# Second attention of a fused embedding model: mask and negated maximum by VectorE, slot orders rewritten

### What does this kernel compute?

```python
h = h + _L1_attn_ref(_layernorm(h, axis=-1), L1_attn_w_q, L1_attn_w_k, L1_attn_w_v, L1_attn_w_o)
...
    q = jnp.einsum('ntc,hdc->nhtd', x_q, w_q)
    k = jnp.einsum('ntc,hdc->nhtd', x_q, w_k)
    v = jnp.einsum('ntc,hdc->nhtd', x_q, w_v)
    a = jnp.einsum('nhtd,nhsd->nhts', q, k) / math.sqrt(q.shape[3])
    t = a.shape[2]
    causal_forbidden = jnp.arange(t)[:, None] < jnp.arange(t)[None, :]
    a = jnp.where(causal_forbidden[None, None], -jnp.inf, a)
    a = jax.nn.softmax(a, axis=3)
    y = jnp.einsum('nhts,nhsd->nthd', a, v).reshape(a.shape[0], t, -1)
    return y @ w_o
```

### What does the change do?

All of it acts where `twin` is false. The mask matmuls are no longer issued, and each score block starts its own accumulation. VectorE moves a duo's scores out of `psS` in one operation, times `exp_scale` plus the mask, to `E`; `masked_done` then allows the next duo into `psS`. The row maximum is taken from `E` and negated, and ScalarE uses it as the bias of the exponentials, whose factor is now the default. The four `rmax` tiles are one for each duo. `ORDER` and the slot orders of TensorE, ScalarE and VectorE are rewritten; among other things the exponentials of duo 3 now stand last in ScalarE's slot.

```diff
@@ -391,7 +391,7 @@
         E = [sb(name + f"E{k}", [P, 8, S], F32) for k in range(DUOS)]
     else:
         E = [room[:, k * 8 * S:(k + 1) * 8 * S].rearrange("p (h k) -> p h k", h=8) for k in range(DUOS)]
-    rmax = [sb(name + f"rmax{k}", [P, 8], F32) for k in range(2)]
+    rmax = [sb(name + f"rmax{k}", [P, 8], F32) for k in range(2 if twin else DUOS)]
     rsum = [sb(name + f"rsum{k}", [P, 8], F32) for k in range(DUOS)]
     rinv = [sb(name + f"rinv{k}", [P, 8], F32) for k in range(DUOS)]
     pT = [sb(name + f"pT{k}", [P, 8, S], F32) for k in range(2)]
@@ -406,6 +406,7 @@
 
     xn_done = sem(name + "xn_done")
     scores_done, max_done, sub_done, exp_done = (sem(name + n) for n in ("scores_done", "max_done", "sub_done", "exp_done"))
+    masked_done = None if twin else sem(name + "masked_done")
     inv_done, scaled, turned, pT_done = (sem(name + n) for n in ("inv_done", "scaled", "turned", "pT_done"))
     filled = [sem(name + f"filled{k}") for k in range(NBANK)]
     copied = [sem(name + f"copied{k}") for k in range(NBANK)]
@@ -423,8 +424,9 @@
                  ("qk", 3), ("proj", 1)]
         BACK = [("oT", 0), ("oT", 1), ("oT", 2), ("oT", 3), ("proj", 0), ("proj", 1)]
     else:
-        ORDER = [("v", 0), ("v", 1), ("v", 2), ("oT", 1), ("v", 3), ("xT", 0), ("xT", 1), ("proj", 0), ("qk", 0), ("qk", 1), ("oT", 2),
-                 ("qk", 2), ("qk", 3), ("oT", 3), ("qk", 4), ("qk", 5), ("proj", 1), ("qk", 6), ("qk", 7), ("oT", 0)]
+        ORDER = [("v", 0), ("v", 1), ("v", 2), ("oT", 1), ("v", 3), ("proj", 0), ("xT", 0), ("xT", 1), ("oT", 2),
+                 ("qk", 0), ("qk", 1), ("qk", 2), ("oT", 3), ("qk", 3), ("qk", 4), ("qk", 5), ("qk", 6), ("proj", 1),
+                 ("oT", 0), ("qk", 7)]
         BACK = [("oT", 1), ("oT", 2), ("oT", 3), ("proj", 0), ("proj", 1)]
 
     def listed(*stages):
@@ -506,8 +508,8 @@
                 if d == 0:
                     wait_copied(pe, (before(p), ("qk", QK_USES - 1) if p.first or not twin else ("proj", 1)))
                 if not (p.first and d == 0):
-                    pe.wait_ge(sub_done, p.val(DUOS, d))
-                for e in range(2):
+                    pe.wait_ge(sub_done if twin else masked_done, p.val(DUOS, d))
+                for e in range(2 if twin else 0):
                     pe.matmul(psS[0:S, 4 * e:4 * e + 4, 0:S], identb[0:S, 0:S], mask[0:S], start=True, stop=False,
                               skip_group_check=True)
                 high, low = qkT[p.p0 % 2]
@@ -517,7 +519,8 @@
                         for e in range(2):
                             tile, row = head_place(i, 2 * (d % 2) + e)
                             m = pe.matmul(psS[0:S, 4 * e + i, 0:S], a[row:row + ROW, tile, s], b[row:row + ROW, QT + tile, s],
-                                          start=False, stop=(i == 3 and n == len(passes) - 1), skip_group_check=True)
+                                          start=(n == 0 and not twin),
+                                          stop=(n == len(passes) - 1 and (i == 3 or not twin)), skip_group_check=True)
                 m.then_inc(scores_done, 1)
 
             def turn(p, d, back=False):
@@ -632,29 +635,29 @@
                 scores(p, 0)
                 shared(p, "v", 2)
                 shared(p, "oT", 1)
+                turn(p, 2, back=True)
                 shared(p, "v", 3)
                 scores(p, 1)
+                shared(p, "proj", 0)
                 shared(p, "xT", 0)
-                turn(p, 2, back=True)
                 shared(p, "xT", 1)
-                shared(p, "proj", 0)
+                scores(p, 2)
+                shared(p, "oT", 2)
+                turn(p, 3, back=True)
                 shared(p, "qk", 0)
                 shared(p, "qk", 1)
-                shared(p, "oT", 2)
-                turn(p, 3, back=True)
+                scores(p, 3)
                 shared(p, "qk", 2)
-                scores(p, 2)
+                turn(p, 0)
+                shared(p, "oT", 3)
                 shared(p, "qk", 3)
-                shared(p, "oT", 3)
                 shared(p, "qk", 4)
-                scores(p, 3)
                 shared(p, "qk", 5)
-                turn(p, 0)
+                shared(p, "qk", 6)
                 shared(p, "proj", 1)
+                shared(p, "oT", 0)
+                shared(p, "qk", 7)
                 turn(p, 1)
-                shared(p, "qk", 6)
-                shared(p, "qk", 7)
-                shared(p, "oT", 0)
 
             slot = slot16 if twin else slot64
             run_slots(pe, slot)
@@ -708,10 +711,13 @@
             def exps(p, d):
                 if ended(p):
                     return
-                act.wait_ge(sub_done, p.val(DUOS, d + 1))
-                scale = w["exp_scale"][0:S, 0:1] if "exp_scale" in w else SCALE
+                act.wait_ge(sub_done if twin else max_done, p.val(DUOS, d + 1))
                 for n in range(8):
-                    m = act.activation(E[d][0:S, n, :], E[d][0:S, n, :], ACT.Exp, scale=scale, accum_out=rsum[d][0:S, n:n + 1])
+                    x, total = E[d][0:S, n, :], rsum[d][0:S, n:n + 1]
+                    if twin:
+                        m = act.activation(x, x, ACT.Exp, scale=SCALE, accum_out=total)
+                    else:
+                        m = act.activation(x, x, ACT.Exp, bias=rmax[d][0:S, n:n + 1], accum_out=total)
                 m.then_inc(exp_done, 1)
 
             def next_high(p):
@@ -751,27 +757,27 @@
                 copy_out(p, "v", 2)
                 copy_out(p, "oT", 1)
                 exps(p, 0)
+                pT_copy(p, 2, back=True)
                 copy_out(p, "v", 3)
                 copy_out(p, "xT", 0)
-                pT_copy(p, 2, back=True)
                 copy_out(p, "xT", 1)
+                exps(p, 1)
+                pT_copy(p, 3, back=True)
                 copy_out(p, "qk", 0)
+                copy_out(p, "oT", 2)
                 copy_out(p, "qk", 1)
-                copy_out(p, "oT", 2)
-                pT_copy(p, 3, back=True)
-                exps(p, 1)
                 copy_out(p, "qk", 2)
                 copy_out(p, "oT", 3)
                 copy_out(p, "qk", 3)
-                exps(p, 2)
-                pT_copy(p, 0)
                 copy_out(p, "qk", 4)
                 copy_out(p, "qk", 5)
-                exps(p, 3)
+                pT_copy(p, 0)
+                exps(p, 2)
                 copy_out(p, "qk", 6)
                 copy_out(p, "qk", 7)
                 copy_out(p, "oT", 0)
                 pT_copy(p, 1)
+                exps(p, 3)
 
             slot = slot16 if twin else slot64
             run_slots(act, slot)
@@ -822,8 +828,19 @@
             def largest(p, d):
                 if ended(p):
                     return
+                if twin:
+                    dve.wait_ge(scores_done, p.val(DUOS, d + 1))
+                    dve.tensor_reduce(rmax[d % 2][0:S, :], psS[0:S, :, 0:S], AX.X, ALU.max).then_inc(max_done, 1)
+                else:
+                    dve.wait_ge(masked_done, p.val(DUOS, d + 1))
+                    dve.tensor_reduce(rmax[d][0:S, :], E[d][0:S], AX.X, ALU.max, negate=True).then_inc(max_done, 1)
+
+            def mask_scores(p, d):
+                if ended(p):
+                    return
                 dve.wait_ge(scores_done, p.val(DUOS, d + 1))
-                dve.tensor_reduce(rmax[d % 2][0:S, :], psS[0:S, :, 0:S], AX.X, ALU.max).then_inc(max_done, 1)
+                dve.scalar_tensor_tensor(E[d][0:S], psS[0:S, :, 0:S], w["exp_scale"][0:S, 0:1],
+                                         mask[0:S, 0:1, :].to_broadcast([S, 8, S]), ALU.mult, ALU.add).then_inc(masked_done, 1)
 
             def subtract(p, d):
                 if ended(p):
@@ -946,30 +963,30 @@
 
             def slot64(p):
                 moments(p)
+                mask_scores(p, 0)
                 inverse(p, 3, back=True)
+                largest(p, 0)
                 aggregate(p)
-                largest(p, 0)
-                subtract(p, 0)
+                low_half(p, "oT", 1)
                 rows(p)
-                low_half(p, "oT", 1)
+                mask_scores(p, 1)
+                inverse(p, 0)
                 largest(p, 1)
                 low_half(p, "xT", 0)
                 low_half(p, "xT", 1)
-                subtract(p, 1)
                 residual(p, 0)
+                mask_scores(p, 2)
+                largest(p, 2)
                 low_half(p, "oT", 2)
                 low_half(p, "qk", 0)
+                inverse(p, 1)
                 low_half(p, "qk", 1)
-                largest(p, 2)
-                inverse(p, 0)
-                subtract(p, 2)
                 low_half(p, "qk", 2)
+                low_half(p, "oT", 3)
+                mask_scores(p, 3)
                 low_half(p, "qk", 3)
-                low_half(p, "oT", 3)
-                inverse(p, 1)
+                low_half(p, "qk", 4)
                 largest(p, 3)
-                subtract(p, 3)
```

(3 more changed lines are left out.)

### What does the profiler show before the change?

One profiled execution on the slowest core, in us unless ns is written; L12 is line 12 of the kernel. 1 busy time (PEld: TensorE's weight loads), 2 busy tenths in 40 slices (PEclk: granted clock), 3 DMA queues, 4 the chain that ended last, 5 costly groups with the idle time before them and its releaser, 6 DMA issues. The chain is left out here.

```text
span 1481.2 us, 40575 instructions
## 1 busy us (share of the span) xinstructions
PE 1377.8 (93%) x14490; PEld 1180.1 (80%) x14490; DVE 1045.6 (71%) x2357; ACT 984.7 (66%) x3470; POOL 473.8 (32%) x534
## 2 busy tenths in 40 slices
PE   7599999999489999999998899999999999985878
PEld 5488888887389999999997688888888888864755
DVE  2488888887477787878774566766776677655976
ACT  2399999998257455444554767777777677763964
POOL 3155555444211112121210222222232223234945
PEclk9799999999799999999999999999999999997965
DMA  9111111000200000000000000000000000000012
GB/s 233 41 39 37 37 37 37 28 28 1 77 8 15 7 14 7 14 7 14 14 0 2 2 2 0 0 0 0 0 0 0 0 0 0 0 2 1 0 31 71
DMA packets 17853, 29.93 MB, mean 20 GB/s; under 512 B 3816, under 2 KB 8648, under 8 KB 17672
## 3 DMA queue, kind: packets, MB, share of 16 engines
q1 hardware_dynamic: 16264, 26.72, 6.2%
q0 software_dynamic: 1536, 2.53, 0.6%
HBM read 24.27 MB, written 3.74 MB: 19 GB/s over the span
## 5 line engine op out<-in xcount | busy, mean ns | idle before, releaser
L1199 ACT ACTIVATE f_silu<-f_psD 128x228 f32<-128x228 f32 x256 | 92.3, 361 | 176.6 <-PE f_psD L277 175.3
L787 POOL TENSOR_TENSOR a_E<-a_E,a_rinv 114x912 f32<-114x912 f32 x64 | 109.4, 1711 | 283.8 <-DVE a_rinv L840 283.8
L826 DVE TENSOR_REDUCE a_rmax<-a_psS 114x8 f32<-114x912 f32 x128 | 141.5, 1106 | 73.5 <-PE a_psS L519 70.7
L714 ACT ACTIVATE a_E<-a_E,a_exp_scale 114x114 f32<-114x114 f32 x512 | 191.6, 383 | 0.5 <-DVE a_E L832 0.5
L860 DVE TENSOR_TENSOR a_qkT_low<-a_psM,a_qkT_high 128x456 f16<-128x456 f32 (+1 forms) x192 | 118.6, 625 | 63.2 <-ACT a_qkT_high L680 53.0
L1329 DVE TENSOR_TENSOR f_hid<-f_silu,f_psW 128x228 f32<-128x228 f32 x256 | 99.5, 389 | 85.2 <-ACT f_silu L1199 68.2
L787 POOL TENSOR_TENSOR f_x<-f_x,a_rinv 114x912 f32<-114x912 f32 x64 | 108.8, 1711 | 118.3 <-DVE a_rinv L840 118.3
L714 ACT ACTIVATE f_x<-f_x 114x114 f32<-114x114 f32 x512 | 144.0, 288 | 0.0
L275 PE MATMUL f_psU<-f_late_high,f_hid_high 128*114 128x256 bf16 x512 | 142.2, 278 | 1.0 <-DVE H L1349 0.2
L277 PE MATMUL f_psU<-f_late_high,f_hid_low 128*114 128x256 bf16 x512 | 139.8, 273 | 0.0
L276 PE MATMUL f_psU<-f_late_low,f_hid_high 128*114 128x256 bf16 x512 | 139.8, 273 | 0.0
(11 more groups left out here) (255 smaller groups left out, 4268.6 us busy)
## 6 DMA issues: line engine op xcount, KB each, us to landing
a_next_piece<-f_late_dram SPq DMA_DIRECT2D x16, 256.0 KB, 2.8
a_after_piece<-a_late_dram SPq DMA_DIRECT2D x16, 256.0 KB, 3.0
f_next_piece<-a_late_dram SPq DMA_DIRECT2D x16, 256.0 KB, 2.7
out_dram<-H SPq DMA_DIRECT2D x32, 114.0 KB
f_x<-patches_dram SPq DMA_DIRECT2D x9, 384.0 KB, 10.3
H<-tok_rows SPq DMA_DIRECT2D x36, 32.0 KB, 4.6
raw_a_qk<-a_qk_dram SPq DMA_DIRECT2D x1, 1024.0 KB, 13.9
tok_W<-tok_W_dram SPq DMA_DIRECT2D x1, 768.0 KB, 4.6
```

The lines of the kernel that those rows point to most:

```text
L714: m = act.activation(E[d][0:S, n, :], E[d][0:S, n, :], ACT.Exp, scale=scale, accum_out=rsum[d][0:S, n:n + 1])
L787: pool.tensor_tensor(E[d][0:S], E[d][0:S], rinv[d][0:S, :].unsqueeze(2).to_broadcast([S, 8, S]), ALU.mult).then_inc(scaled, 1)
L826: dve.tensor_reduce(rmax[d % 2][0:S, :], psS[0:S, :, 0:S], AX.X, ALU.max).then_inc(max_done, 1)
L1199: act.activation(act_s[j % 2][:].rearrange("p s k -> p (s k)"), psD[j % 2][:, 0:PAIR], ACT.Silu).then_inc(silu_done, 1)
```

### What were the times without the change?

| what | value |
|---|---|
| time, median of 3 runs | 1483.31 us |
| the profiled execution: own time, span | 1483.18 us, 1481.2 us |
| TensorE matmul busy | 1377.8 us (93%) |
| VectorE busy | 1045.6 us (71%) |
| ScalarE busy | 984.7 us (66%) |
| GpSimd busy | 473.8 us (32%) |
| mean granted TensorE clock | 0.952 |
| first and last exponential of the second attention start at | 818.9 us, 1324.0 us |

### What was expected?

TensorE was taken to bound the second attention. Removing its mask matmuls, 64 duos at 0.38 to 0.48 us, was taken as 26 us saved, with nothing added for other engines or orders: 1457.5 us, range 1451 to 1468.

### Faster or slower?

Faster: a run takes 1.2% less time than it did.

The changed kernel takes 1466.35 us (median of 4 runs, 1465.73 to 1466.88) against 1483.70 us before: a ratio of 0.9881, 95% interval 0.9870 to 0.9893, or 17.3 us less. The profiled execution after took 1465.73 us, with a span of 1464.0 us.

What follows compares the result with a forecast made beforehand.

Steps and rivals of the forecast that it cites:

- main term: In the second attention, taking the mask matmuls out of TensorE's stream saves 24 to 31 us, taken as 26.
- TensorE bounds the stage: In the second attention's inner 480 us TensorE is busy 474.13 us, so only shortening its stream saves time.
- A mask pair is worth 0.38 to 0.48 us: Each pair of mask matmuls removed from TensorE's stream saves this; over 64 duos 24 to 31 us.
- The changeover to the small score products: On TensorE, part of a mask pair's 0.48 us that may stay without the pair, estimated at 0.10 us.
- VectorE's work stays about the same: Two VectorE passes over a duo's 912 score elements before and after, a pass being 1.106 us.
- If the bias costs nothing, 49 us of ScalarE's time go: ScalarE's 512 exponentials fall from 383 to 288 ns each; off the path, but slack for the new orders.
- the slack that the prediction counted on: Spare ScalarE time for the new orders, from 49 us less busy time in the exponentials.
- Each bank and tile is ready about 1 us before TensorE wants it: Under the new orders, each bank and transposed tile in a slot is ready about 1 us or more early.
- The 6 us of idle on TensorE: TensorE's idle time in the second attention before the change; so the orders themselves can give back little.
- The strongest way to be slower: Duo 3's exponentials delay the values' copies; TensorE stands 3.1 us in each of 16 slots: 1506 us; slower had chance 0.06.

### Why was the prediction right in its main term and too high in the saving?

The change made the kernel 17.3 us faster (1483.70 to 1466.35 us, ratio 0.9881, interval 0.9870 to 0.9893). The main cause is that TensorE, which sets the pace of the second attention, no longer issues 128 mask matmuls. The new arithmetic alone, under the old orders, took 1461.90 us (0.9848), 21.7 us less than before. The new orders alone, with the old arithmetic, took 1495.52 us, 12.0 us more than before. So the whole gain is the arithmetic's, and the orders as they were written took 4.4 us of it back (1461.90 to 1466.35 us). The saving of 17.3 us lies below the 24 to 31 that the prediction worked out. That the time still lay inside 1451 to 1468 is owed to the width of that range: no term of the sum stood for a loss by the orders.

- **TensorE bounds the stage: right.** Before, it was busy for all of 430 us of whole slots, and a slot took 32.71 us. With the mask matmuls gone and no waits left it was full again, at 31.02 us a slot.
- **A mask pair is worth 0.38 to 0.48 us, 24 to 31 us in all: right in kind and nearly in size.** Two pairs of kernels price it. Under the old orders a slot fell from 32.71 to 31.29 us, 0.36 us a pair; a new wait of weight loads for VectorE's row pass took 0.12 us a slot back there, and without it a pair is 0.39 us. Under the new orders it is 0.44 us at most: 32.78 us a slot with unused mask matmuls, 31.02 without them, and 0.38 us if a wait of weight loads in the first of the two counts in full. At 0.38 to 0.44 us the 64 duos give 24 to 28 us; 26 had been taken. The changeover to the small score products, estimated to stay at 0.10 us a pair, stayed at 0.09 us under the old orders, in the distances between TensorE's starts.
- **VectorE's work stays about the same: right for the scores, wrong for its neighbours.** The mask pass takes 1.158 us where the subtraction took 1.107, and the maximum 1.10 us in SBUF as in PSUM. But the final norm's row pass went from 0.477 to 1.182 us a half. The change had moved the inverse of duo 2 ahead of it, and GpSimd's scaling of duo 2 then ran beside it. With the inverse alone put back behind, it took 0.477 us again. The attention norm's row pass rose too, from 1.02 to 1.20 us a half, in every kernel with the new orders; where the two waits below were taken away it cost TensorE nothing that is listed.
- **If the bias costs nothing, 49 us of ScalarE's time go: the condition didn't hold.** The exponentials took 383 ns with a factor from a tile and 382 ns with a bias from a tile; only those with neither from a tile, in the first attention, took 288 to 289. It cost no time here, since ScalarE is not on the path, but the slack that the prediction counted on was not there. The Trainium skill, page "ScalarE: Activation LUTs", section "What ACT_TABLE_LOAD costs", says that each per-partition pointer operand of an activation adds about 93 ns to one with immediates, whichever operand it is; the trace agrees with 93 to 95 ns.
- **Each bank and tile is ready about 1 us before TensorE wants it, so the orders give back little: this is the step that failed.** Product 7 of the next pair's queries and keys waited 0.65 us in each slot for the PSUM bank that product 5 still held. ScalarE had made its half of the copy 4.1 us before VectorE began its own (992.54 against 996.65 us); VectorE's half stood behind the second residual, which waited 2.87 us for the output projection. With the old orders a value product, issued later in the slot, took that bank next, and no wait for it is listed. What has to be followed is what stands ahead of each copy in VectorE's order, and not only when engines have time. The 6 us of idle on TensorE, from which the prediction also took that the orders can change little, lay behind the whole slots: up to 1280 us it had none.
- **There were two such waits, one mostly under the other.** Taking away the bank's wait alone, by moving VectorE's copy ahead of the residual, gave nothing (1467.54 us, 31.87 us a slot): TensorE then stood 0.47 us a slot for a mask pass that the slowed norm pass delays. Moving the inverse of duo 2 behind the norm pass alone gave 4.8 us (1461.60 us), of which 1.7 in the twelve slots. Both together gave 11.2 us (1455.16 us, ratio 0.9804, interval 0.9788 to 0.9820). The two waits thus cost 31.81 - 31.02 = 0.79 us a slot; in the distances between TensorE's starts 0.65 of it lies at product 7 and 0.14 at the scores that wait for the mask pass. Without the two waits the kernel was 28.6 us faster than the one before (1483.72 to 1455.16 us), with them 17.3, and 6.7 us faster than the same arithmetic under the old orders (1461.90 us).
- **The strongest way to be slower, exponentials at the end of the slot holding up the values' copies: not seen.** No wait of TensorE for those copies is listed in whole slots.

What stays open: 5.9 of the 17 us lie between the last whole slot and the attention's last residual, and no run separates the masks, the orders and the granted clock there (it stood at its lower level, 0.5, for 6.8 us of that stretch before and for 3.4 us after). Of the 0.27 us by which a slot is shorter in the new orders without waits (31.02) than in the old (31.29), 0.12 is the wait of weight loads in the old; the other 0.15 lies where one kind of product follows another in TensorE's stream, and was not tested.

### What carries over to other kernels?

Work that is taken off the engine that sets the pace is priced by the distance between starts in its stream, less the changeover that stays, and that price held. When orders are rewritten at the same time, ask for each buffer which instruction frees it and what that instruction stands behind on its own engine; a copy behind an operation that waits is late however idle the engine is. A wait that is removed without gain need not have been harmless: look at what the engine waits for next, and take both away before concluding. An empty list of waits of the matmuls does not prove a full stream: look at the weight loads too, and sum the distances between starts.

### What did the runs show of the hardware?

- An exponential over 114 elements takes the same 382 to 383 ns whether its per-partition operand is the factor or the bias, and 288 to 289 ns without one; the distance between starts was 0.37 against 0.28 us.
- Two row passes of VectorE (one operand from the residual rows, one from the norm's factors, both in SBUF) took 0.87 to 0.88 us when GpSimd was idle and 2.23 us beside a scaling of GpSimd that takes 1.71 us; one of the two passes was held, to 1.84 us, and ended 0.28 us after the scaling. The Trainium skill, page "SBUF — State Buffer", section "Who interferes with whom", says that a VectorE instruction with two SBUF inputs contends with a GpSimd instruction that reads SBUF. The trace agrees: 2.23 - 0.88 = 1.35 us more. VectorE's mask pass (scores from PSUM) and its maximum (one operand) beside the same scaling stayed at 1.17 and 1.10 us.
- The row maximum over 912 elements takes 1.10 us from SBUF as from PSUM.
